# Expert search of the last stage: 16-bit place rows by expert, token marks with the tile innermost, stationary columns read with a step

**Trace summary.** One profiled execution on the slowest core, in us unless ns is written; L12 is line 12 of the kernel. 1 busy time (PEld: TensorE's weight loads), 2 busy tenths in 40 slices (PEclk: granted clock), 3 DMA queues, 4 the chain that ended last, 5 costly groups with the idle time before them and its releaser, 6 DMA issues. The chain is left out here.

```text
span 1016.1 us, 19505 instructions
## 1 busy us (share of the span) xinstructions
PE 871.9 (86%) x6482; PEld 769.7 (76%) x6482; DVE 653.8 (64%) x1704; ACT 444.8 (44%) x914; POOL 220.7 (22%) x233
## 2 busy tenths in 40 slices
PE   5569887799999967899989998956999799999994
PEld 3346654799999966788778777835878699999994
DVE  2447765766666545576777767745676588887871
ACT  1446654433333324565654665522211155555551
POOL 4511110200000010213122312221000134454442
PEclk9978989799999977999999999985699899999997
DMA  3983550000000000000000000003400356666651
GB/s 96 284 206 94 116 130 11 2 1 1 2 0 0 1 0 1 1 2 1 2 1 2 0 0 0 2 0 81 137 16 24 98 177 204 209 225 220 222 168 16
DMA packets 28486, 69.90 MB, mean 69 GB/s; under 512 B 7978, under 2 KB 20042, under 8 KB 26026
## 3 DMA queue, kind: packets, MB, share of 16 engines
q1 hardware_dynamic: 21514, 60.99, 19.5%
q0 software_dynamic: 6912, 8.13, 4.1%
HBM read 57.97 MB, written 11.14 MB: 68 GB/s over the span
## 5 line engine op out<-in xcount | busy, mean ns | idle before, releaser
L637 DVE SCALAR_TENSOR_TENSOR ta_sq<-ta_sq,causal 128x512 f32<-128x512 f32 x96 | 66.9, 711 | 48.0 <-ACT ta_sq L546 46.2
L183 POOL TENSOR_TENSOR rstd<-vareps,neg_half 128x2 f32<-128x2 f32 x32 | 23.3, 729 | 320.9 <-DVE vareps L161 320.8
L546 ACT ACTIVATE ta_sq<-bank 128x512 f32<-128x512 f32 x96 | 56.4, 598 | 62.4 <-PE bank L440 62.1
L2044 POOL DMA_INDIRECT out<-ec_y,ec_ids x32 | 54.8, 1712 | 92.4 <-ACT ec_y L2296 87.5
L1000 DVE SCALAR_TENSOR_TENSOR h<-bank,re_comb,h 128x192 f32<-128x192 f32 (+1 forms) x128 | 47.5, 413 | 40.7 <-PE bank L823 39.2
L2196 PE MATMUL bank<-ec_wd,ec_act_e 128*128 128x192 f32 x384 | 70.2, 325 | 0.0
L2475 DVE TENSOR_TENSOR ec_wgu_low<-ec_wgu,ec_wgu_high 128x512 fp32r<-128x512 f32 x96 | 66.2, 693 | 2.9
L879 ACT ACTIVATE re_relu<-bank 128x512 f32<-128x512 f32 x56 | 33.4, 596 | 78.2 <-PE bank L785 78.0
L440 PE MATMUL bank<-ta_qs,ta_ks 96*128 96x256 bf16 x192 | 39.8, 307 | 29.1 <-DMA ta_ks<-qk_parts 24.9
L2183 PE MATMUL bank<-ec_xgt_high,ec_wgu_high 128*128 128x256 f32 x192 | 60.2, 314 | 2.9 <-DVE ec_xgt_high L2481 2.9
L2196 PEld LDWEIGHTS bank<-ec_wd,ec_act_e 128*128 128x128 f32 x384 | 61.8, 190 | 0.0
(11 more groups left out here) (283 smaller groups left out, 2671.6 us busy)
## 6 DMA issues: line engine op xcount, KB each, us to landing
ec_wgu<-in_wgu SPq DMA_DIRECT2D x16, 1536.0 KB, 7.3
ec_wd<-in_wd SPq DMA_DIRECT2D x16, 576.0 KB, 3.8
qk_parts<-ta_parts SPq DMA_DIRECT2D x8, 576.0 KB, 3.0
ta_ks<-qk_parts SPq DMA_DIRECT2D x48, 96.0 KB, 4.5
ta_qs<-qk_parts SPq DMA_DIRECT2D x8, 288.0 KB, 3.9
w<-in_w SPq DMA_DIRECT2D x1, 1792.0 KB, 7.7
w<-in_w SPq DMA_DIRECT2D x1, 1728.0 KB, 11.7
ta_qs<-qk_parts SPq DMA_DIRECT2D x8, 192.0 KB, 4.2
```

What stands on the lines that cost most here:

```text
L546: act.activation(sq[:, (AJ * s + hd) % NSQ, :, :], pscore[hd % 2][:, :].rearrange("p (t n) -> p t n", t=TT), ACT.Square, bias=1.0, scale=0 ...
L637: dve.scalar_tensor_tensor(out=one, in0=one, scalar=1.0, in1=m.causal[:, :, :], op0=ALU.add, op1=ALU.mult).then_inc(weighted, 1)
L2044: pool.indirect_dma_start(out[:, :], bass.IndirectOffsetOnAxis(ap=ids[:, s, t:t + 1], axis=0), y[:, s, t, :], None, compute_op=ALU.add).th ...
```

**Starting point.**

| what | value |
|---|---|
| median of 3 runs | 1019.37 us (1018.8 to 1020.48) |
| the profiled execution, own time | 1017.89 us |
| its span in the trace | 1016.1 us |
| busy: PE, PEld, DVE, ACT, POOL | 871.9, 769.7, 653.8, 444.8, 220.7 us |
| `onehot` comparison (L2421), VectorE | 16 times, 36.5 us in all, 2284 ns each |
| matmuls of the search (L2120), TensorE | 256 times, 8.7 us in all |
| weight loads of the search (L2120) | 256 times, 8.6 us in all |
| granted TensorE clock 798.0 to 810.5 us | 0.75 |
| granted TensorE clock 810.5 to 814.5 us | 0.50 |
| granted TensorE clock 814.5 to 1002.0 us | 1.00 |

**Computes.**

```python
n = b * l                                   # 2048 tokens, d = 192, E = 16
x = hidden_states.reshape(n, d)
scores = jax.nn.sigmoid(x @ gate_weight.T)
capacity = math.ceil(n / E * TOP_K)         # 256
topk_score, topk_ids = jax.lax.top_k(scores.T, capacity)
xg = x[topk_ids]
gate = jax.nn.silu(jnp.einsum('ecd,efd->ecf', xg, Wg))
up = jnp.einsum('ecd,efd->ecf', xg, Wu)
out = jnp.einsum('ecf,edf->ecd', gate * up, Wd)
out = out * topk_score[..., None]
y = jnp.zeros((n, d), x.dtype).at[topk_ids.reshape(-1)].add(out.reshape(-1, d))
shared = jax.nn.silu(hidden_states @ Ws_g.T) * (hidden_states @ Ws_u.T) @ Ws_d.T
return y + shared
```

**Patch.**

`place_rows` holds the folded places as bf16, one row of 16 tiles for each expert; it is written by the instruction that before wrote them back into `place`. `onehot` has the place outside and the tile inside, and a constant of the same shape, `place1` (1 to 128, each repeated 16 times), is loaded in place of `iota1` (1 to 256). The comparison so has three bf16 operands. Each stationary operand of the search, `onehot[:, :, t]`, now has its 128 columns 16 elements apart; before, `onehot[:, t, :]` had them side by side.

```diff
-        onehot = sb("onehot", [P, NT, P], BF16)
+        onehot = sb("onehot", [P, P, NT], BF16)
+        place_rows = sb("place_rows", [P, E1, NT], BF16)
...
-        m.iota1 = m.load("iota1", [P, CAP], BF16, stage=4, sb=sb)
+        m.place1 = m.load("place1", [P, P, NT], BF16, stage=4, sb=sb)
...
                     for t in range(NT):
-                        last = pe.matmul(pl[:, 0:TT], onehot[:, t, :], half_ids[:, t, :],
+                        last = pe.matmul(pl[:, 0:TT], onehot[:, :, t], half_ids[:, t, :],
                                          start=(t == 0), stop=(t == NT - 1))
...
-                    dve.scalar_tensor_tensor(out=place[:, :, :], in0=late_half[:, :, :], scalar=-float(P),
+                    dve.scalar_tensor_tensor(out=place_rows[:, :, :].rearrange("p e t -> p t e"), in0=late_half[:, :, :], scalar=-float(P),
                                              in1=place[:, :, :], op0=ALU.mult, op1=ALU.add).then_inc(place_ready, 1)
...
-                    dve.tensor_tensor(onehot[:, :, :], wide(m.iota1[:, 0:P], 1, NT),
-                                      place[:, :, one].broadcast_to([P, NT, P]), ALU.is_equal).then_inc(hot, 1)
+                    dve.tensor_tensor(onehot[:, :, :], m.place1[:, :, :],
+                                      place_rows[:, one, :].broadcast_to([P, P, NT]), ALU.is_equal).then_inc(hot, 1)
...
-    A["iota1"] = np.ascontiguousarray(np.broadcast_to(np.arange(1, CAP + 1, dtype=f), (P, CAP))).astype(bf)
+    A["place1"] = np.ascontiguousarray(np.broadcast_to((p + 1).astype(f)[None, :, None], (P, P, NT))).astype(bf).reshape(P, -1)
```

**Outcome.** Run time went up by 0.89%.

The changed kernel took 1029.83 us (median of 4 runs, 1025.37 to 1031.7) beside 1019.92 us for the kernel before (4 runs, 1018.8 to 1021.67). The ratio is 1.0089 with a 95% interval of 1.0052 to 1.0126: the change made the kernel slower by about 0.9%. The profiled execution took 1025.37 us, its span is 7.5 us longer than that of before.

What follows compares the result with a forecast made beforehand. The prediction took TensorE to bound the kernel through the experts. From 1019.4 us it took 2.1 for two comparisons on the path and added 0.9 for the larger constant: 1018.2 us, within 1015.8 to 1024.5 us.

Steps and rivals of the forecast that it cites:

- TensorE bounds the experts, so a shorter comparison gives nothing there: Through the experts: TensorE busy all 167.70 us, VectorE 131.61, so a shorter comparison there only frees VectorE, gaining nothing.
- The comparison falls from 2.28 to 1.2 us: VectorE's comparison of 2048 elements: three packed bf16 operands give two elements per step, about 1.07 us less each.
- Two comparisons on the path give 2.1 us back: Start of the experts: only the comparisons for experts 0 and 1 set the end; shortening both takes off 2.1 us.
- the held-up store of the rows: First store of the rows, queued behind the larger constant: delays the third batch's normalising, which needs its buffer, about 0.9 us.
- A higher clock around 800 us may give one microsecond more: Around 800 us: if less waiting keeps TensorE's clock up, one microsecond more may come off; not in the sum.
- The new constant costs 0.9 us: Load of 512 KB in place of 64 KB ahead of the rows' first store: 1.7 us more transfer, about 0.9 us delay.
- the store's slack: Gap between the rows' first store landing, about 701.1 us, and the third batch's normalising starting at 701.88 us.
- The step of the stationary columns: Search's 16 loads read columns 32 bytes apart: at half pace 0.38 us per expert, 6.1 us, ending 1024.3; chance a third.

**Why the prediction was wrong.**

The main cause of the slowdown is the stepped stationary operand. For each expert TensorE turns the token marks into token numbers with 16 pairs of a weight load and a small matmul, here called a search. With the 128 bf16 columns of each load 32 bytes apart, a search takes 0.96 us in place of 0.38 us; one load takes 175 in place of 96 ns. TensorE's list is full through the experts (176.00 of 176.00 us busy at the full clock), so each expert takes 12.59 us in place of 12.01 us. With the columns side by side again and the rest of the change kept (fast comparison, 16-bit places, 512 KB constant), an expert takes 12.01 us and the ratio to the kernel before is 0.9990 (0.9961 to 1.0018), beside 1.0089 for the change.

Point by point:

- *TensorE bounds the experts, so a shorter comparison gives nothing there.* Right. VectorE's part of that stretch fell (131.61 of 167.70 us before, 119.61 of 176.00 us after) and nothing followed from it.
- *The comparison falls from 2.28 to 1.2 us.* Right: 1218 ns. The Trainium skill, page "VectorE: DVE Perf Modes", section "Side-by-side: where the cycles go for N=2048 bf16", gives about 2293 and 1224 ns for one and two elements at a time; the traces agree with 2284 and 1218 ns. Runs of two elements are enough: with the places stored in pairs it is 1218 ns too.
- *Two comparisons on the path give 2.1 us back.* Each got 1.07 us shorter, but expert 0's first matmul began only 1.22 us earlier. The first comparison gave almost nothing: it started 1.02 us later and so ended only 0.04 us earlier. 0.75 us of that delay is a term that the sum left out: the instruction that writes the 16-bit places with a step of 32 bytes took 1.25 in place of 0.43 us, on the same path. The other 0.27 us is what was left there of the held-up store of the rows (below). The second comparison gave its 1.07 us, and 0.10 us came from the shared network's last 12 products (3.44 in place of 3.54 us). Then the clock took half: both kernels run at 1.2 GHz from the first expert matmul to about 814.5 us, so that 24 matmuls ran there in place of 18, and the search for expert 2 began 0.64 us earlier, not 1.22.
- *A higher clock around 800 us may give one microsecond more.* It did not in the two traces of the changed kernel, whose last 12 products took 3.44 and 3.61 us. In one trace each with the columns side by side, with them 4 bytes apart, and with fp32 places, the clock stayed up and they took 2.22 us, 1.32 us less than in the kernel before. What decides between the two is open.
- *The new constant costs 0.9 us.* Right in kind, too large. The prediction put 1.7 us more on the transfer, of which the store's slack took 0.8 us. The slowest store landed 1.2 us later (5.1 for 3.9 us), the normalising behind it began 0.47 us later, and at the place rows' writing 0.27 us was left.
- *The step of the stationary columns.* This is where the prediction failed. It named the stepped loads as the strongest way to a slower kernel but gave them one chance in three and left them out of its sum, because no row of the kernel before had a stepped stationary operand; and it priced them at twice the time, 0.38 us more for each of 16 experts, 6.1 us. Measured: two and a half times the time, 0.58 us more for each of the 14 searches inside the full list, 8.2 us. The two searches ahead of the first expert's matmuls run while TensorE would wait anyway. The measured 1029.83 us lies above both the forecast 1018.2 us and the range's end at 1024.5 us.

The traces account for 7.5 of the 9.9 us between the medians. The other launches behind these medians have no trace, so the rest is not placed. The early stages, the same program in all kernels, can hold it: they ended between 694.0 and 701.7 us over eight traces of eight launches, and the changed kernel's last stage took 329.6 and 329.7 us in two of them. Run again, 10 times beside 27 runs of the kernel before, the medians differed by 7.4 us (1028.63 and 1021.23 us).

What the step costs, by its width, was measured with the rest of the change kept: 0.38 us per search at 4 bytes, 0.50 at 8, 0.91 at 16, 0.96 at 32. This goes with a rule of the Trainium skill, page "SBUF — State Buffer", section "Door 1: The DMA port swizzle (why `[64,N]` ≈ `[32,N]`)": on-chip memory is read in 16-byte lines, and an operand reads at full speed while at least two elements in a row come from one line. By that rule bf16 would be free up to 8 bytes and slow from 16 on; the runs agree on where the fall lies, but 8 bytes is not quite free (0.50 for 0.38 us). The same note of the Trainium skill also gives 8 bf16 elements as the distance that is free; that is 16 bytes, where a search took 0.91 us, so the measurement decides against this figure. The Trainium skill's page "TensorE: Matmul & The Clock Gate", section "Weight-path perf modes — Fast Weight Load (FWL) and DoubleRow", says that the fast load of 128 16-bit columns takes them "packed or strided"; it names no cost for a step. Whoever reads this as no cost would keep a search at 0.38 us, which the runs bear out at 4 bytes and not at 16 and 32. Whether the fast load is off there, or on and short of data, no run tells: the time between 4 and 32 bytes rises in parts, which fits the second, but that is argued and not shown.

**What to carry to other kernels.**

Which engine's list is full decides: here 1.07 us was saved 16 times on VectorE, 14 of them where nothing waited for it, and 0.58 us lost 14 times on TensorE, which had no room, and the second is what the time shows. When a layout is turned so that one engine reads it packed, look at who else reads it: 128 bf16 columns of a stationary operand were free 4 bytes apart, a little slower at 8, and 2.4 times slower at 16. If both sides are wanted, group the inner index by two (tile pairs innermost, or each value stored twice): the comparison took 1218 ns and the search 0.38 us at once, which left the whole kernel within its measurement's uncertainty of the one before.

**What the runs showed of the hardware that was not expected.**

- Writing bf16 with a step of 32 bytes is slow on VectorE: 256 elements took 1.25 us. In the kernel before, the same instruction took 0.43 us packed in fp32, and with fp32 places 64 bytes apart 0.60 us; with bf16 places 4 bytes apart two of them took 0.78 us together. The distance alone is not the reason, since the fp32 one lies further apart; the case doesn't show what is.

The line of the kernel with the bf16 places 4 bytes apart, then that of the one with fp32 places, on their timelines:

```profile
796.32 0.78 DVE L2410 SCALAR_TENSOR_TENSOR ec_place_pairs<-ec_late_half,ec_place 128x256 bf16<-128x256 f32 x2
```

```profile
803.18 0.60 DVE L2409 SCALAR_TENSOR_TENSOR ec_place_rows<-ec_late_half,ec_place 128x256 f32<-128x256 f32 x1
```

- A slower load lengthens the record of the matmul beside it too: the 2-column multiplications rose from 163 to 201 ns beside their loads' 96 to 175 ns, although nothing about them had changed.
- Time gained just ahead of a stretch at half the clock was worth half in the changed kernel: 1.22 us at the first expert matmul had become 0.64 us by the third search, because the clock rose at the same 814.5 us in both traces. That need not be so: with the places stored in pairs the first expert matmul came 2.96 us earlier after the last stage's begin than in the kernel before and the third search 3.14 us earlier, and the clock rose 117.1 in place of 120.5 us after that begin.
